# Attention step of an audio tower in another order: values one batch behind, projections two, both exponentials first

## The chip, the cores and the metric

The kernel runs on one core of one Trainium2 chip. The metric is the device time of one execution in microseconds. Several executions are timed and their median is taken; one more execution is profiled, and every number of the trace below is from that one.

## What is computed

The reference, cut to what matters: a tokenizer (a convolution and a projection, folded here into one matrix), one attention block with a residual, and a mixture of eight experts that each pick 512 tokens. The change touches the attention alone.

```python
h = tok(x)                                   # 16 batches, 128 tokens, 256 features
xh = layernorm(h)
q, k, v = project(xh)                        # 16 heads of 16; half of q and k is rotated (rope)
scores = einsum('bhqd,bhkd->bhqk', q, k) / sqrt(16)
att = softmax(where(causal, scores, -inf))
h = h + (einsum('bhqk,bhkd->bhqd', att, v) -> (b, t, c)) @ Wc
xf = layernorm(h).reshape(-1, 256)
probs = softmax(xf @ router_w + router_b)
G, idx = top_k(probs.T, 512)                 # eight experts, 512 tokens each
h = h + scatter_add(idx, (relu(xf[idx] @ w1 + b1) @ w2 + b2) * G)
```

## The kernel before, in words

**Stages.** After a start-up (weights loaded and folded, convolution, statistics) comes a loop over the 16 batches, one `step(b)` a batch, about 34 to 200 us into the span. Then the second normalisation and the router, the choice of tokens, and the experts. Precision is kept by splitting float32 values into a high and a low 16-bit part: three matmuls with parts stand for one.

**Engines and order.** Each engine (PE, ACT, DVE, POOL, and SP for DMA) has a program of its own, written by hand as `step` functions; the order of the calls in them is the order on the engine, and the engines meet only at semaphores. Nothing is scheduled by a planner. The middle steps stand in a hardware loop (`Fori`) of two steps.

**One step of batch b.** Names are those of the functions.
- PE: `scores_for_max(b, half)` computes the scores of eight heads (half 0 or 1) into the PSUM banks `ring[half]` (8 matmuls, and `masked`, 4 matmuls of 64 rows by 512 columns that add the causal mask). `xhat_t(n)` transposes the normalised features of batch n = b+2, `qk(n)` and `v(b+1)` project. `max_t` transposes the split row maxima. `scores_t(b, half)` computes the same scores again, transposed, with the negative row maximum added (16 matmuls and `masked`). `values(b-1, half)` multiplies the exponentials with v (24 matmuls), into the PSUM bank `tail`. `yn_t` and `out_proj` transpose the divided result and project it with Wc, in the same bank.
- DVE: `row_max(b, half)` reduces `ring[half]` to `negmax`, `split_max` splits `negmax` into `mst` (a cast, then a subtraction), `low_xT`, `rope(n)`, `split_qk(n)`, `low_v`, `norm1`, `divide(b-1)` (y by its denominator), `add_attention(b-1)` (residual), `stats`.
- ACT: `high_xT`, `save_qk`, `save_mT`, `high_v`, `high_q`, then `exp_high(b)` (the exponential of half 0 straight into the high copy `ph`), `exp(b, 0)` (the same into `pT`, float32), `save_ynT`, `exp(b, 1)`.
- `high_p` on DVE (L807) casts half 1 of `pT` into the high copy. POOL then makes `low_p(b, half)`, pT minus its high copy (L370), for both halves.
- SP: `transpose_parts(n)` transposes q and k of batch n by DMA, and `store_rows` writes the residual of a finished batch.

`negmax` lies in PSUM, in the bank `front` into which `xhat_t` writes, so that the first row maximum waits until `low_xT` has read that bank (L813). Lines of the wait and of the split:

```python
        negmax = front[:, 320:320 + H]
...
                    ve.wait_ge(xT_lo, min(b + 3, NB) if isinstance(b, int) else b + 3)
...
                cp(mst[:, :].rearrange("q (s c) -> q s c", s=2)[:, :, 0:H], both).then_inc(s_mhi, 1)
                ve.wait_ge(s_mhi, at(b, 1))
                tt(mst[:, :].rearrange("q (s c) -> q s c", s=2)[:, :, H:2 * H], both,
                   mst[:, :].rearrange("q (s c) -> q s c", s=2)[:, :, 0:H], ALU.subtract).then_inc(mst_ready, 1)
```

**The end of the stage.** In the last step DVE also runs `early_roots`: the statistics of 14 batches and their inverse square roots, 14 aggregates and 14 small instructions one behind the other. After it `low_p(15, 1)` runs on DVE, not on POOL.

Of the kernel before, what the change touches and what calls it, by code (L numbers as in the profile page):

```python
# [79 lines left out]
def build(nc, a, out, table):  # L80
    with ExitStack() as ctx:  # L81
# [65 lines left out]
        vv = [sb(f"vv{i}", [P, 2, H, DH + 1], F16) for i in range(2)]  # L147
        negmax = front[:, 320:320 + H]
# [288 lines left out]
        def _(pe):  # L437
# [72 lines left out]
            def masked(half, mask):  # L510

                for c, part in enumerate(sides):
                    for s, rows in enumerate(sides):
                        x = mm(ring[half][part, s * 512:(s + 1) * 512].rearrange("a (h b) -> a h b", h=4),
                               ident_bf[rows, rows], mask[rows, c, :].unsqueeze(1).to_broadcast([SLOT, 4, P]),
                               start=False, stop=True, skip_group_check=True)
                return x

            def scores_for_max(b, p, half):
                pe.wait_ge(exp_done[half], b)  # L520
                pe.wait_ge(qkT_in, at(16 * b, 16))
                for j in range(4):
                    i = 4 * half + j
                    for s, rows in enumerate(sides):
                        mm(ring[half][:, s * 512 + j * P:s * 512 + (j + 1) * P], qT[p][rows, i, :], kT[p][rows, i, :],
                           start=j == 0, stop=False, skip_group_check=True)
                masked(half, mask_qk).then_inc(S_ready[half], 1)
# [5 lines left out]
            def scores_t(b, p, half):  # L533
                if not half:
                    pe.wait_ge(mT_saved, at(b, 1))
                pe.wait_ge(row_maxed[half], at(b, 1))
                for left, right in ((kT[p], qT[p]), (pick, None)):
                    for j in range(4):
                        i = 4 * half + j
                        for s, rows in enumerate(sides):  # L540
                            mm(ring[half][:, s * 512 + j * P:s * 512 + (j + 1) * P], left[rows, i, :],
                               right[rows, i, :] if right else mT[rows, :], start=j == 0 and left is not pick, stop=False,
                               skip_group_check=True)
                masked(half, mask_kq).then_inc(T_ready[half], 1)
# [75 lines left out]
            v(0, 0)  # L620
            pe.wait_ge(h_saved, PAIRS - 1)
            pe.wait_ge(bf_ready, 1)
            pe.wait_ge(pick_ready, 1)
            step(0, 0, has_tail=False, has_conv=True)
            pe.wait_ge(ld_later, 16)
            step(1, 1)
            with pe.Fori(2, NB - 5, 2) as b:
                step(b, 0)
                step(b + 1, 1)
            step(NB - 4, 0)  # L630
            step(NB - 3, 1)
            step(NB - 2, 0, has_front=False)
            step(NB - 1, 1, has_front=False, has_v=False)
            values(NB - 1, 1, 0)
            values(NB - 1, 1, 1)
# [100 lines left out]
        def _(ve):  # L736
# [39 lines left out]
            def rope(b):  # L776
# [5 lines left out]
                x.then_inc(s_rot2, 1)  # L782
                ve.wait_ge(s_rot1, at(b, 1))
                ve.wait_ge(s_rot2, at(b, 1))
                tt(qk[:, :, DE:], rot1[:, :, :], rot2[:, :, :], ALU.add).then_inc(rope_done, 1)
# [31 lines left out]

            def split_max(b):
# [3 lines left out]
                both = negmax.unsqueeze(1).to_broadcast([P, 2, H])  # L822
# [24 lines left out]
            def step(b, p, has_front=True, has_v=True, has_tail=True, has_next=True, has_stats=True, has_conv=False,  # L847
                     has_root=False):
                n, o = at(b, 2), at(b, -1)
                if has_tail:  # L850
                    high_p(o)
                if has_front:
                    low_xT(n, p)
                row_max(b, 0)
                row_max(b, 1)
                split_max(b)
                if has_front:
                    rope(n)
                if has_tail:
                    divide(o)  # L860
                if has_front:
                    split_qk(n)
                if has_v:
                    low_v(at(b, 1), 1 - p)
# [10 lines left out]
                if has_stats:  # L875
                    stats(at(b, -2), s_stats2)
                if not has_v:
                    early_roots()
                if has_tail:
                    add_attention(o)  # L880
# [74 lines left out]
            rope(0)  # L955
# [5 lines left out]
            rope(1)  # L961
# [4 lines left out]
            step(0, 0, has_tail=False, has_stats=False, has_conv=True)  # L966
# [3 lines left out]
            step(1, 1, has_stats=False, has_root=True)  # L970
            with ve.Fori(2, NB - 5, 2) as b:
                step(b, 0)
                step(b + 1, 1)
            step(NB - 4, 0)
            step(NB - 3, 1, has_next=False)
            step(NB - 2, 0, has_front=False, has_next=False)
            step(NB - 1, 1, has_front=False, has_v=False, has_next=False)
# [9 lines left out]

            stats(NB - 2, s_stats2)
            high_p(NB - 1)
# [198 lines left out]
        def _(sc):  # L1188
# [15 lines left out]
            def high_v(b, p):  # L1204
                sc.wait_ge(v_ready, at(b, 1))
                sc.wait_ge(pv_done[1], at(b, -1))
                copy(vv[p][:, 0, :, 0:DH], v_ps[:, 0:C].rearrange("p (h d) -> p h d", d=DH)).then_inc(v_hi, 1)
# [49 lines left out]
            def step(b, p, has_front=True, has_v=True, has_tail=True, has_conv=False):  # L1257
                n, o = at(b, 2), at(b, -1)
                if has_front:
                    high_xT(n, p)  # L1260
                    save_qk(n)
                save_mT(b)
                if has_v:
                    high_v(at(b, 1), 1 - p)
# [4 lines left out]
                exp_high(b)  # L1269
                exp(b, 0)  # L1270
                if has_tail:
                    save_ynT(o)
                exp(b, 1)

# [41 lines left out]
            step(0, 0, has_tail=False, has_conv=True)  # L1316
            sc.wait_ge(ld_later, 16)
            sc.activation(wr_parts[:, 0, :, :], wr[:, :, :], ACT.Copy, scale=WSCALE).then_inc(wr_hi, 1)
            step(1, 1)
            with sc.Fori(2, NB - 5, 2) as b:  # L1320
                step(b, 0)
                step(b + 1, 1)
            step(NB - 4, 0)
            step(NB - 3, 1)
            step(NB - 2, 0, has_front=False)
            step(NB - 1, 1, has_front=False, has_v=False)
# [43 lines left out]
        def _(gp):  # L1370
# [23 lines left out]
            for i in range(2):  # L1394
# [7 lines left out]
            for i in range(2):  # L1402
# [125 lines left out]
```

## Time and profile before

| What | Value |
|---|---|
| Median of 3 runs | 472.38 us (471.66 to 473.86) |
| Profiled execution, its own time | 472.48 us |
| Its span, first to last instruction | 470.7 us |
| PE busy, share of the span | 370.8 us, 79% |
| DVE busy | 339.3 us, 72% |
| ACT busy | 223.2 us, 47% |
| POOL busy | 209.0 us, 44% |
| Mean granted clock of PE | 0.888 of full |

The span is the time from the first to the last instruction; what lies around it is 1.8 us. A busy share is a mean over stages with different limits: a step of the attention loop has to be read from its own rows. In a timeline each row has the start in us, the duration in us, the engine, the line, the operation with its output and inputs, how many instructions were merged, and, in brackets, the idle time before it and what ended it. Durations of matmuls overlap, so that the next group starts before the one ahead is over.

### The profile page before, as it was taken

The numbers are of one execution on the slowest core, as the hardware profiler recorded it, in microseconds if no ns is written. First come the engines' busy times: TensorE is split into PE (matmuls) and PEld (weight loads), VectorE is DVE, ScalarE is ACT, GpSimd is POOL, SyncE is SP. The second block draws the span as 40 slices with busy tenths as digits, with TensorE's granted clock in tenths as the row PEclk, the third lists the DMA queues.
The fourth block names the chain that finished last, engine by engine and source line by source line (L and its number), as shares of the span: only waits on it lengthen the run. The fifth ranks groups of instructions, "written<-read, shape, count | busy, mean of one in ns | idle before, by whom it ended". The sixth has DMA issues, their size and how long they took to land. (4 is left out here: it accounts for less than half of the span.)

```text
span 470.7 us, 10483 instructions
## 1 busy us (share of the span) xinstructions
PE 370.8 (79%) x3932; PEld 241.1 (51%) x3932; DVE 339.3 (72%) x756; ACT 223.2 (47%) x349; POOL 209.0 (44%) x158
## 2 busy tenths in 40 slices
PE   5978887887888887767233129999999999999993
PEld 3434555544555555445122014858585857676662
DVE  1889787877778886677899734868686868666641
ACT  2734444555444444413300016675849494949440
POOL 2301743334444333318920052667584838480613
PEclk9997999999999998756555557999999999999997
DMA  8929323223432222000050520182727364544303
GB/s 279 319 45 263 64 58 56 56 56 68 80 75 56 57 57 57 13 13 12 2 184 2 178 63 29 47 224 54 216 62 209 80 194 117 161 145 114 46 11 36
DMA packets 55601, 45.38 MB, mean 96 GB/s; under 512 B 35121, under 2 KB 51506, under 8 KB 54962
## 3 DMA queue, kind: packets, MB, share of 16 engines
q1 hardware_dynamic: 49426, 36.44, 27.5%
q0 software_dynamic: 6144, 8.52, 9.7%
q8 instruction: 20, 0.33, 0.3%
q14 instruction: 11, 0.09, 0.1%
HBM read 28.11 MB, written 8.45 MB: 78 GB/s over the span
## 5 line engine op out<-in xcount | busy, mean ns | idle before, releaser
L370 POOL TENSOR_TENSOR ph<-pT,ph 128x1024 f16<-128x1024 f32 x31 | 66.0, 2130 | 111.4 <-ACT pT L1229 101.7
L692 PE MATMUL ring<-qkT,wh 128*128 128x512 f16 x384 | 87.7, 387 | 1.4 <-DVE qkT L1144 1.4
L1384 POOL DMA_INDIRECT out<-parts,token_of x32 | 68.4, 2138 | 34.4 <-DVE parts L1160 30.1
L1377 POOL DMA_INDIRECT got<-token_rows,token_of x32 | 40.3, 1258 | 83.6 <-DVE token_of L1124 40.4
L1149 DVE TENSOR_TENSOR xwin<-pT,xwin 128x512 f16<-128x512 f32 x64 | 44.1, 691 | 39.2 <-ACT pT L1347 39.1
L1342 ACT ACTIVATE xwin<-ring,b1e 128x512 f16<-128x512 f32 x64 | 44.0, 687 | 57.3 <-PE ring L692 56.0
L692 PEld LDWEIGHTS ring<-qkT,wh 128*128 128x128 f16 x384 | 37.6, 99 | 45.9 <-issue 3.3
L1347 ACT ACTIVATE pT<-ring,b1e 128x512 f32<-128x512 f32 x64 | 43.5, 680 | 0.0
L711 PE MATMUL ring<-wh,xwin 128*128 128x256 f16 x384 | 43.2, 273 | 0.0
L711 PEld LDWEIGHTS ring<-wh,xwin 128*128 128x128 f16 x384 | 37.6, 98 | 4.4
L814 DVE TENSOR_REDUCE front<-ring 128x8 f32<-128x1024 f32 x32 | 37.8, 1226 | 1.9
L1229 ACT ACTIVATE pT<-ring,lift 128x1024 f32<-128x1024 f32 x32 | 35.6, 1117 | 0.0
L890 DVE SCALAR_TENSOR_TENSOR wh<-stage,wh 128x1024 f16<-128x1024 f32 x28 | 33.9, 1212 | 0.0
L568 PE MATMUL tail<-later,ynT 128*128 128x256 f32 x64 | 19.8, 436 | 17.8 <-ACT ynT L1190 17.8
L1249 ACT ACTIVATE wh<-stage 128x1024 f16<-128x1024 f32 x32 | 31.3, 1069 | 0.0
L656 PE MATMUL front<-reach,ones_bf 128*128 128x56 bf16 x160 | 10.9, 228 | 23.0 <-DVE reach L1054 23.0
L1190 ACT ACTIVATE qkT<-v_ps 128x512 f16<-128x512 f32 x8 | 4.8, 598 | 49.6 <-PE v_ps L680 49.6
L839 DVE TENSOR_TENSOR resid<-tail,resid 128x256 f32 (+1 forms) x16 | 6.8, 424 | 28.1 <-PE tail L568 28.0
L496 PE MATMUL qk_ps<-wqkv,xT 128*128 128x512 f16 x96 | 25.8, 409 | 1.1 <-ACT xT L1190 0.6
L553 PE MATMUL tail<-vv,ph 128*128 128x17 f16 x256 | 22.8, 173 | 2.9 <-DVE ph L370 1.5
L1201 ACT ACTIVATE qk<-qk_ps 128x256 f32<-128x256 f32 x16 | 6.2, 385 | 38.4 <-PE qk_ps L496 38.4
L553 PEld LDWEIGHTS tail<-vv,ph 128*128 128x128 f16 x256 | 20.2, 97 | 7.3 <-issue 5.3
(209 smaller groups left out, 797.6 us busy)
## 6 DMA issues: line engine op xcount, KB each, us to landing
stage<-in_w SPq DMA_DIRECT2D x16, 1024.0 KB, 6.5
stage<-in_wd SPq DMA_DIRECT2D x3, 1024.0 KB, 9.9
token_rows<-rows SPq DMA_DIRECT2D x1, 2112.0 KB, 7.9
out<-resid SPq DMA_DIRECT2D x16, 128.0 KB, 1.7
b<-in_b SPq DMA_DIRECT2D x1, 1024.0 KB, 18.1
later<-in_later SPq DMA_DIRECT2D x1, 777.0 KB, 16.1
xwin<-in_xwin SPq DMA_DIRECT2D x2, 384.0 KB, 8.8
early<-in_early SPq DMA_DIRECT2D x1, 644.0 KB, 12.8
```

The source lines that it names most:

```text
L370: e.tensor_tensor(ph[:, 1, h, :], pT[:, h, :], ph[:, 0, h, :], ALU.subtract).then_inc(p_lo[half], 1)
L553: mm(o, ph[:, 0, n, :], vv[p][:, 0, h, :], start=True, stop=False)
L692: x = mm(o, W1[p][i][:, k, f * P:(f + 1) * P], gT[j][:, k, :], start=n == 0, stop=n == len(split_terms) - 1)
L711: x = mm(o, hid[i][:, f, t * P:(t + 1) * P], W2[p][j][:, f, :], start=n == 0, stop=n == len(terms) - 1)
L814: ve.tensor_reduce(negmax[:, 8 * half:8 * half + 8], ring[half][:, :].rearrange("q (h k) -> q h k", h=8), AX.X, ALU.max, negate=True).then ...
L890: x = ve.scalar_tensor_tensor(lo, src, WSCALE, hi, ALU.mult, ALU.subtract)
L1149: tt(hid[1][:, f, :], relu[:, f % 4, :], hid[0][:, f, :], ALU.subtract).then_inc(hid_lo, 1)
L1229: sc.activation(flat(pT[:, 8 * half:8 * half + 8, :]), ring[half][:, :], ACT.Exp, bias=lift[:, :]).then_inc(exp_done[half], 1)
L1342: sc.activation(hid[0][:, f, :], h1, ACT.Relu, bias=bias, scale=1.0 / WSCALE).then_inc(hid_hi, 1)
L1347: sc.activation(relu[:, f % 4, :], h1, ACT.Relu, bias=bias, scale=1.0 / WSCALE).then_inc(relu_done, 1)
L1377: gp.indirect_dma_start(got[p][:, t, :], None, table, bass.IndirectOffsetOnAxis(ap=token_of[:, e, t:t + 1], axis=0)).then_inc(got_in, 16)
L1384: gp.indirect_dma_start(out_rows, bass.IndirectOffsetOnAxis(ap=token_of[:, e, t:t + 1], axis=0), contrib[:, t, :], None, compute_op=ALU.ad ...
```

## The change

**What it does.**
- PE: `values(b-1)` moves behind `scores_t` of the same half, `yn_t` and `out_proj` are now those of batch b-2 and stand ahead of `v` and behind `max_t`; `xhat_t` is that of batch b+3 and closes the step.
- ACT: the exponential into the high copy is gone. Both halves are exponentiated once, into `pT`, and both high copies are ACT copies from SBUF: `high_p(b, 0)` behind the two exponentials, `high_p(b-1, 1)` early in the next step. `save_ynT` is that of batch b-2.
- DVE: `high_p` is gone. `divide` is that of b-2 and opens the step, `low_xT` stands between the two row maxima, `rope` is cut into `rotate` and `join` with `add_attention(b-2)` between them.
- `negmax` moves from PSUM to SBUF and the wait of the first row maximum on `xT_lo` goes. `vv` has four buffers instead of two, and the loops are unrolled by four.
- `masked` writes only the 64 columns that its diagonal block needs in one of its two row blocks: two of four mask matmuls shrink to 4 x 64 columns.
- After the last step: `yn_t`, `out_proj`, `divide` and `add_attention` of batch 14 come with `early_roots` between the last two on DVE.

**How rows move on DVE.** One step inside the loop, before. `mst` is the split row maximum, `ring` the scores, `rot` and `qk` belong to `rope`, `rden` and `yn` to `divide`, `resid` to `add_attention`.

```order
L807 CAST ph<-pT 128x1024
L765 REGISTER_ALU
L766 TENSOR_TENSOR xT<-front,xT 128x256
L814 TENSOR_REDUCE front<-ring 128x8 x2
L823 CAST mst<-front 128x2x16
L825 TENSOR_TENSOR mst<-front,mst 128x2x16
L779 TENSOR_TENSOR rot<-qk_ps,early 128x256
L781 TENSOR_TENSOR rot<-qk_ps,early 128x128 x2
L785 TENSOR_TENSOR qk<-rot 128x32x8
L831 RECIPROCAL rden<-tail 128x16
L834 TENSOR_TENSOR yn<-tail,rden 128x256
```

The same place now.

```order
L814 REGISTER_ALU
L817 TENSOR_REDUCE negmax<-ring 128x8
L773 REGISTER_ALU
L774 TENSOR_TENSOR xT<-front,xT 128x256
L817 TENSOR_REDUCE negmax<-ring 128x8
L826 CAST mst<-negmax 128x2x16
L828 TENSOR_TENSOR mst<-negmax,mst 128x2x16
L787 TENSOR_TENSOR rot<-qk_ps,early 128x256
L789 TENSOR_TENSOR rot<-qk_ps,early 128x128 x2
L842 ISA
L842 TENSOR_TENSOR resid<-tail,resid 128x256
L795 TENSOR_TENSOR qk<-rot 128x32x8
```

The cast L807 of half 1 is gone, both inputs of the split (L826, L828) are `negmax` and `mst`, and the attention sum (L842) stands ahead of `join` (L795).

**How rows move on ACT.** The end of one step and the beginning of the next, before: `parts` is `high_q`, L1223 the exponential into the high copy, L1229 the exponentials into `pT`.

```order
L1190 ACTIVATE parts<-qk 128x32x16
L1223 ACTIVATE ph<-ring,lift 128x1024
L1229 ACTIVATE pT<-ring,lift 128x1024
L1234 REGISTER_ALU
L1190 ACTIVATE ynT<-tail 128x256
L1229 ACTIVATE pT<-ring,lift 128x1024
```

Now.

```order
L1216 REGISTER_ALU
L1195 ACTIVATE parts<-qk 128x32x16
L1234 ACTIVATE pT<-ring,lift 128x1024 x2
L1195 ACTIVATE ph<-pT 128x1024
L1198 REGISTER_ALU
L1195 ACTIVATE xT<-front 128x256
L1195 ACTIVATE ph<-pT 128x1024
```

The two exponentials (L1234) follow each other, the two copies `ph<-pT` stand behind them, one of them in the next step behind `high_xT`, and the transpose's copy to `ynT` no longer parts the exponentials.

**The diff, cut to its core.**

```diff
-        vv = [sb(f"vv{i}", [P, 2, H, DH + 1], F16) for i in range(2)]
-        negmax = front[:, 320:320 + H]
+        vv = [sb(f"vv{i}", [P, 2, H, DH + 1], F16) for i in range(4)]
+        negmax = sb("negmax", [P, H])
...
-            def masked(half, mask):
+            def masked(half, mask, whole):
                 for c, part in enumerate(sides):
+                    cols = slice(0, P) if c == whole else part
...
-            def step(b, p, has_front=True, has_v=True, has_tail=True, has_conv=False):
-                n, o = at(b, 2), at(b, -1)
+            def step(b, r, has_xhat=True, has_front=True, has_v=True, has_tail=True, has_out=True, has_conv=False):
+                p = r % 2
                 scores_for_max(b, p, 0)
+                scores_for_max(b, p, 1)
                 if has_front:
-                    xhat_t(n)
-                scores_for_max(b, p, 1)
-                if has_tail:
-                    values(o, 1 - p, 0)
-                if has_front:
-                    qk(n, p)
+                    qk(at(b, 2), p)
+                if has_out:
+                    yn_t(at(b, -2))
                 if has_v:
                     v(at(b, 1), 1 - p)
...
                 max_t(b)
+                if has_out:
+                    out_proj(at(b, -2))
+                scores_t(b, p, 0)
                 if has_tail:
-                    values(o, 1 - p, 1)
-                scores_t(b, p, 0)
+                    values(at(b, -1), (r - 1) % 4, 0)
                 scores_t(b, p, 1)
                 if has_tail:
-                    yn_t(o)
-                    out_proj(o)
+                    values(at(b, -1), (r - 1) % 4, 1)
+                if has_xhat:
+                    xhat_t(at(b, 3))
...
-            def high_p(b):
-                ve.wait_ge(exp_done[1], at(b, 1))
-                ve.wait_ge(pv_done[1], b)
-                cp(ph[:, 0, H // 2:, :], pT[:, H // 2:, :]).then_inc(p_hi[1], 1)
...
-                    ve.wait_ge(xT_lo, min(b + 3, NB) if isinstance(b, int) else b + 3)
...
+            def step(b, r, has_front=True, has_v=True, has_out=True, has_next=True, has_conv=False, has_root=False):
+                p, n, o = r % 2, at(b, 2), at(b, -2)
+                if has_out:
+                    divide(o)
+                row_max(b, 0)
                 if has_front:
                     low_xT(n, p)
-                row_max(b, 0)
                 row_max(b, 1)
                 split_max(b)
                 if has_front:
-                    rope(n)
-                if has_tail:
-                    divide(o)
+                    rotate(n)
+                if has_out:
+                    add_attention(o)
                 if has_front:
+                    join(n)
                     split_qk(n)
...
+            divide(NB - 2)
+            early_roots()
+            add_attention(NB - 2)
             stats(NB - 2, s_stats2)
-            high_p(NB - 1)
             low_p(ve, NB - 1, 1)
...
-            def exp_high(b):
-                sc.wait_ge(T_ready[0], at(b, 1))
-                sc.wait_ge(pv_done[0], b)
-                sc.activation(flat(ph[:, 0, 0:H // 2, :]), ring[0][:, :], ACT.Exp,
-                              bias=lift[:, :]).then_inc(p_hi[0], 1)
+            def high_p(b, half):
+                sc.wait_ge(exp_done[half], at(b, 1))
+                sc.wait_ge(pv_done[half], b)
+                h = slice(8 * half, 8 * half + 8)
+                copy(flat(ph[:, 0, h, :]), flat(pT[:, h, :])).then_inc(p_hi[half], 1)
...
                 if has_front:
                     high_xT(n, p)
+                if has_tail:
+                    high_p(at(b, -1), 1)
+                if has_front:
                     save_qk(n)
+                if has_out:
+                    save_ynT(at(b, -2))
+                if has_v:
+                    high_v(at(b, 1), (r + 1) % 4)
                 save_mT(b)
...
-                exp_high(b)
                 exp(b, 0)
-                if has_tail:
-                    save_ynT(o)
                 exp(b, 1)
+                high_p(b, 0)
```

## Rows read from the trace of the kernel before

**Rows 1.** Busy time by stretch: us, busy us of PE, PEld, DVE, ACT, POOL, clock, DMA.
```profile
56.00:188.00 132.00, 107.62 (x1707) 67.90 (x1703) 102.83 (x250) 65.19 (x111) 53.86 (x26) 0.99 0.31 63
```

**Rows 2.** Timeline of ACT: the exponentials into the high copy, batches 2 and 15.
```profile
62.70 1.10 ACT L1223 ACTIVATE ph<-ring,lift 128x1024 f16<-128x1024 f32 x1
...
197.69 1.11 ACT L1223 ACTIVATE ph<-ring,lift 128x1024 f16<-128x1024 f32 x1 [1.91 <-PE ring L514]
```

**Rows 3.** Timeline of PE, step of batch 13: start us, us, engine, line, what.
```profile
175.34 0.23 PE L531 MATMUL front<-ident_bf,mst 128*128 128x128 bf16 x1 [0.61 <-DVE mst L825]
...
175.44 0.17 PE L553 MATMUL tail<-vv,ph 128*128 128x17 f16 x1
...
176.12 0.40 PE L541 MATMUL ring<-qkT 64*128 64x128 f16 x8
...
177.01 0.40 PE L541 MATMUL ring<-qkT 64*128 64x128 f16 x8
...
179.58 1.13 PE L568 MATMUL tail<-later,ynT 128*128 128x256 f32 x4 [1.24 <-ACT ynT L1190]
...
180.64 0.40 PE L525 MATMUL ring<-qkT 64*128 64x128 f16 x8
```

**Rows 4.** Timeline of DVE, steps of batches 13 and 14.
```profile
171.86 0.42 DVE L766 TENSOR_TENSOR xT<-front,xT 128x256 f16<-128x256 f32 x1
...
172.42 2.36 DVE L814 TENSOR_REDUCE front<-ring 128x8 f32<-128x1024 f32 x2
...
174.87 0.19 DVE L823 CAST mst<-front 128x32 bf16<-128x32 f32 x1
...
176.11 0.43 DVE L785 TENSOR_TENSOR qk<-rot 128x256 f32<-128x256 f32 x1
...
180.75 0.42 DVE L839 TENSOR_TENSOR resid<-tail,resid 128x256 f32<-128x256 f32 x1 [1.86 <-PE tail L568]
...
181.09 0.98 DVE L807 CAST ph<-pT 128x1024 f16<-128x1024 f32 x1
```

**Rows 5.** Timeline of ACT, step of batch 13.
```profile
176.57 0.63 ACT L1190 ACTIVATE parts<-qk 128x512 f16<-128x512 f32 x1
...
177.13 1.11 ACT L1223 ACTIVATE ph<-ring,lift 128x1024 f16<-128x1024 f32 x1
...
178.15 1.11 ACT L1229 ACTIVATE pT<-ring,lift 128x1024 f32<-128x1024 f32 x1
...
179.41 1.13 ACT L1229 ACTIVATE pT<-ring,lift 128x1024 f32<-128x1024 f32 x1
```

**Rows 6.** Timeline of POOL, steps of batches 13 and 14.
```profile
171.81 2.12 POOL L370 TENSOR_TENSOR ph<-pT,ph 128x1024 f16<-128x1024 f32 x1 [0.63 <-DVE ph L807]
...
179.40 2.13 POOL L370 TENSOR_TENSOR ph<-pT,ph 128x1024 f16<-128x1024 f32 x1 [5.47 <-ACT pT L1229]
```

**Rows 7.** Timelines of DVE and of POOL in the step of batch 1.
```profile
44.26 2.13 POOL L370 TENSOR_TENSOR ph<-pT,ph 128x1024 f16<-128x1024 f32 x1 [24.04 <-ACT pT L1229]
...
46.00 0.42 DVE L968 SCALAR_TENSOR_TENSOR wr_parts<-later,wr_parts 128x16 f16<-128x16 f32 x1
...
46.35 0.68 DVE L807 CAST ph<-pT 128x1024 f16<-128x1024 f32 x1
```

**Rows 8.** Timelines of DVE and of POOL in the last step.
```profile
199.96 2.12 POOL L370 TENSOR_TENSOR ph<-pT,ph 128x1024 f16<-128x1024 f32 x1 [5.40 <-ACT pT L1229]
...
200.03 2.08 DVE L360 TENSOR_SCALAR newton<-newton 128x14 f32<-128x14 f32 x1
```

**Rows 9.** Costliest groups of the page: ACT's copies of weights from SBUF.
```profile
L1249 ACT ACTIVATE wh<-stage 128x1024 f16<-128x1024 f32 x32 | 31.3, 1069 | 0.0
```

**Rows 10.** Timeline of DVE at the end of the attention stage.
```profile
197.28 1.04 DVE L753 BATCH_NORM_AGGREGATE mv<-st 128x2 f32<-128x6 f32 x14
...
203.18 0.42 DVE L839 TENSOR_TENSOR resid<-tail,resid 128x256 f32<-128x256 f32 x1
...
206.89 0.26 DVE L831 RECIPROCAL rden<-tail 128x16 f32<-128x16 f32 x1 [0.91 <-PE tail L555]
```

More of the change, by code:

```diff
@@ L508, in _ @@
             sides = (slice(0, SLOT), slice(SLOT, P))
-            def masked(half, mask):
+            def masked(half, mask, whole):
                 for c, part in enumerate(sides):
+                    cols = slice(0, P) if c == whole else part
                     for s, rows in enumerate(sides):
-                        x = mm(ring[half][part, s * 512:(s + 1) * 512].rearrange("a (h b) -> a h b", h=4),
-                               ident_bf[rows, rows], mask[rows, c, :].unsqueeze(1).to_broadcast([SLOT, 4, P]),
+                        x = mm(ring[half][part, s * 512:(s + 1) * 512].rearrange("a (h b) -> a h b", h=4)[:, :, cols],
+                               ident_bf[rows, rows],
+                               mask[rows, c, cols].unsqueeze(1).to_broadcast([SLOT, 4, cols.stop - cols.start]),
                                start=False, stop=True, skip_group_check=True)
@@ L620, in _ @@
             v(0, 0)
+            xhat_t(2)
             pe.wait_ge(h_saved, PAIRS - 1)
@@ L623, in _ @@
             pe.wait_ge(pick_ready, 1)
-            step(0, 0, has_tail=False, has_conv=True)
+            step(0, 0, has_tail=False, has_out=False, has_conv=True)
             pe.wait_ge(ld_later, 16)
[L626 to L635, printed above, removed]
+            step(1, 1, has_out=False)
+            step(2, 2)
+            with pe.Fori(3, NB - 8, 4) as b:
+                for i in range(4):
+                    step(b + i, (3 + i) % 4)
+            for b in range(NB - 5, NB - 3):
+                step(b, b % 4)
+            step(NB - 3, 1, has_xhat=False)
+            step(NB - 2, 2, has_xhat=False, has_front=False)
+            step(NB - 1, 3, has_xhat=False, has_front=False, has_v=False)
+            yn_t(NB - 2)
+            out_proj(NB - 2)
+            values(NB - 1, 3, 0)
+            values(NB - 1, 3, 1)
             yn_t(NB - 1)
@@ L782, in rope, with join @@
                 x.then_inc(s_rot2, 1)
+            def join(b):
                 ve.wait_ge(s_rot1, at(b, 1))
@@ L821, in split_max @@
                 ve.wait_ge(mT_ready, b)
-                both = negmax.unsqueeze(1).to_broadcast([P, 2, H])
+                both = negmax[:, :].unsqueeze(1).to_broadcast([P, 2, H])
                 cp(mst[:, :].rearrange("q (s c) -> q s c", s=2)[:, :, 0:H], both).then_inc(s_mhi, 1)
@@ L874, in step @@
                     aggregate(range(EARLY, NB), first_stats, 2)
[L875 to L880, printed above, removed]
+                if has_out:
+                    stats(o, s_stats2)
             def expert_bias(e, p):
@@ L954, in _ @@
             ve.wait_ge(zeroed, 2)
-            rope(0)
+            rotate(0)
+            join(0)
             split_qk(0)
@@ L960, in _ @@
             conv_stats(2)
-            rope(1)
+            rotate(1)
+            join(1)
             conv_stats(3)
@@ L965, in _ @@
             conv_stats(4)
[L966 removed]
+            step(0, 0, has_out=False, has_conv=True)
             ve.wait_ge(wr_hi, 1)
@@ L969, in _ @@
                                     ALU.mult, ALU.subtract).then_inc(wr_lo, 1)
[L970 to L974, printed above, removed]
+            step(1, 1, has_out=False, has_root=True)
+            step(2, 2)
+            with ve.Fori(3, NB - 8, 4) as b:
+                for i in range(4):
+                    step(b + i, (3 + i) % 4)
+            for b in range(NB - 5, NB - 3):
+                step(b, b % 4)
             step(NB - 3, 1, has_next=False)
-            step(NB - 2, 0, has_front=False, has_next=False)
-            step(NB - 1, 1, has_front=False, has_v=False, has_next=False)
+            step(NB - 2, 2, has_front=False, has_next=False)
+            step(NB - 1, 3, has_front=False, has_v=False, has_next=False)
             def norm2(g, p):
@@ L1315, in _ @@
             high_q(1)
-            step(0, 0, has_tail=False, has_conv=True)
+            step(0, 0, has_tail=False, has_out=False, has_conv=True)
             sc.wait_ge(ld_later, 16)
             sc.activation(wr_parts[:, 0, :, :], wr[:, :, :], ACT.Copy, scale=WSCALE).then_inc(wr_hi, 1)
[L1319 to L1326, printed above, removed]
+            step(1, 1, has_out=False)
+            step(2, 2)
+            with sc.Fori(3, NB - 8, 4) as b:
+                for i in range(4):
+                    step(b + i, (3 + i) % 4)
+            for b in range(NB - 5, NB - 2):
+                step(b, b % 4)
+            step(NB - 2, 2, has_front=False)
+            step(NB - 1, 3, has_front=False, has_v=False)
+            high_p(NB - 1, 1)
+            save_ynT(NB - 2)
             save_ynT(NB - 1)
@@ L1391, in expert @@
                     add(e, p, t)
-            for i in range(2):
+            for i in range(4):
                 gp.memset(vv[i][:, :, :, :], 0.0)
@@ L1401, in _ @@
             gp.wait_ge(zeroed, 1)
-            for i in range(2):
+            for i in range(4):
                 x = gp.memset(vv[i][:, 0, :, DH], VSCALE)
```

22 lines of the change are left out of this document (8 added, 14 removed).

## The prediction

> **What bounds the kernel now.** I read four views, in this order: the busy time by stretch, the timeline of one attention step engine by engine, the same timeline at the few places where VectorE (DVE) and GpSimd (POOL) work at once, and the start and end of the attention stage. From 56 to 188 us no engine is full: PE is busy 107.6 of 132 us, DVE 102.8, ScalarE (ACT) 65.2 [rows 1]. The stage is a chain that goes round once a batch. The exponential into the high copy starts at 62.70 for batch 2 and at 197.69 for batch 15, 13 steps later: 134.99/13 = 10.38 us a step [rows 2]. The reader is to follow the chain in batch 13: scores for the exponentials (PE, 176.12), exponential into the high copy (177.13), exponential of half 0 (178.15), y transposed, exponential of half 1 (179.41), output projection (179.58), next scores (180.64), then on DVE the attention sum (180.75), the high copy of half 1 (181.09), the two row maxima (2.45 us from 172.42 to 174.87), the split of the maxima, and `max_t` on PE (175.34) [rows 3 to 5]. POOL has two low parts of 2.13 us in it, which nobody waits for long [rows 6].
>
> **The rows that decide.** The change puts POOL's two low parts back to back and puts `negmax` in SBUF, so the first thing to read is what a DVE instruction does while POOL is in a low part.
> - In the prologue an instruction of 16 elements with two SBUF inputs starts at 46.00 and takes 0.42; POOL's low part ends at 44.26 + 2.13 = 46.39, and the instruction at 46.42, 0.03 later [rows 7].
> - The Newton step of 14 elements at 200.03 takes 2.08 and ends 202.11; POOL's low part ends at 199.96 + 2.12 = 202.08: again 0.03 later [rows 8].
> - The cast of half 1 takes 0.68 at 46.35, when POOL's part is nearly over, but 0.98 at 181.09, where POOL's goes on to 181.53 [rows 4, 6, 7].
> - The row maxima (172.42, 1.18 each) and `low_xT` (171.86, 0.42) run under the low part of 171.81 to 173.93 and lose nothing; they read PSUM, and SBUF at most once [rows 4, 6].
>
> So a DVE instruction that reads SBUF with two inputs, or casts from SBUF, waits until POOL's low part is over. `split_max` is two such instructions once `negmax` lies in SBUF: a cast, then a subtraction with `negmax` and `mst` as inputs. Before, `negmax` was in PSUM.
>
> The Trainium skill (SBUF — State Buffer, Who interferes with whom) states the same for DVE and GpSimd: a cast in a two-port mode, or two SBUF inputs against a GpSimd instruction that reads SBUF, and whichever came first keeps the shared ports for its whole length. By that rule the change puts a wait into its own critical chain and the sum is the one below; if only casts were held, as a reader of the 0.98 row alone would say, one of the two instructions of `split_max` would still be held.
>
> **The change part by part.**
>
> *The loop.* Let R be the end of POOL's second low part, when `split_max` is let go. The held cast ends R+0.03 instead of 0.19 after its start, so `max_t`, which comes 0.47 after the cast's start (174.87 to 175.34), comes at R+0.31. The output projection now stands behind it: +0.10 (175.34 to 175.44), its sums are there 1.13 later and the attention sum on DVE 0.04 after that, R+1.58 (179.58 to 180.71 to 180.75) [rows 3, 4]. `join` follows at +0.34 (180.75 to 181.09), `high_q` on ACT at +0.46 (176.11 to 176.57), the exponential of half 0 at +0.56 (176.57 to 177.13): R+2.94 [rows 4, 5]. On PE `scores_t` of half 0 begins at R+0.41+1.06 = R+1.47, half 1 after 0.89 of its own and 0.68 of values (175.44 to 176.12), R+3.04, and its exponential 1.01 later, R+4.05 (176.12 to 177.13) [rows 3, 5]. The high copy of half 0 now stands behind both exponentials: +1.02, R+5.07 (177.13 to 178.15). As a copy from SBUF it costs 1.07, by the row of ACT's weight copies of the same shape [rows 9]: R+6.14. POOL starts 0.14 after its input (178.15 + 1.11 = 179.26 to 179.40), R+6.28, and needs 2 x 2.13: the next R is at **10.54**. Half 1's high copy (ACT, next step) ends near R+7.4, before POOL asks for it at R+8.4, so it is covered by the first low part. Where does `split_max` come in this? From the start of `scores_t`, PE has 0.89 + 0.68 + 0.89 + 0.68, the new `xhat_t` (0.37 by estimate, a group of two like those in the prologue) and the first scores (0.75, the 1.01 of `scores_t` less its second set of eight): 4.26. DVE has 2.45 for the maxima and 0.34 for `low_xT`: 7.05. That is R+8.52, inside POOL's 4.26 us (R+6.28 to R+10.54) with 2 us to spare on either side. Each step `split_max` is held some 2 us. 10.54 - 10.38 = +0.16 a step, 13 steps: **+2.0**.
>
> *What leaves the chain.* High copy of half 1 from DVE (0.91 of issue), the wait of the row maximum on `low_xT` (0.56 from 171.86 to 172.42 instead of 0.34), one of three ACT passes before half 1's exponential, y's transpose. All of it would gain; under R all of it is slack. That is why the step order buys nothing here.
>
> *Masks.* Half of the mask matmuls shrink from 512 to 256 columns. The four run side by side in 0.41, so the two long ones may well still set the time; 0 to 0.1 us each time, of which two a step lie in the chain: 0 to -2.6. I take 0, nearest to what four at once in 0.41 suggests, and keep -2.6 for the range. `vv` four deep, its memsets on an idle POOL, unrolling by four: 0, covered by the start-up loads and by the sequencers that run ahead; if code had to be waited for, 0.1 us a step by estimate, +1.3.
>
> *Start-up.* `xhat_t(2)` moves ahead of the first scores and the first row maximum no longer waits. Bound 0 to -2 (two steps, each at most the wait that goes and its `xhat_t`). I take **-1.0**.
>
> *The end.* Before, `early_roots` (14 aggregates in 1.04, then 14 small instructions) ran from 197.28, beside the last `scores_t`, and the last `divide` came at 206.89, 9.20 after the exponential's start at 197.69; the attention sum at 203.18 stood behind the roots already [rows 2, 10]. Now `early_roots` stands behind `divide(14)`, which needs `values` of batch 14, which stand behind the last `scores_t` of half 1. Counted from that exponential, at the slow clock of this stretch: half 1 done +2.4, values +3.2, roots begin +3.6, aggregates to +4.7. POOL's last low part begins there too (exponential +2.4, copy +3.5 to +4.5) and holds the first root instruction until +6.8. Thirteen more at 0.21 (estimate from 2.8 us of such rows) make +9.6, attention sum and statistics +10.7, the low part on DVE +11.9, values and `divide` +12.6. **+3.4**, between 0.5 (if the roots pass POOL and cover half) and 5.
>
> **Sum:** 472.5 (the profiled execution's own time; the median of the three is 472.38) + 2.0 - 1.0 + 3.4 = **476.9 us**. The forecast's own range is 473.5 to 481: masks and a smaller end down, 0.2 us a step of extra spacing and the larger end up.
>
> **Rivals.**
> 1. *The split is not held* (other side). If DVE gets in between POOL's two low parts with both instructions, or so small an instruction isn't held, the step is what PE and DVE need from `scores_t` to `scores_t`: 7.05 + 0.47 + 0.10 + 1.06 = 8.68, and 0.7 less in the last two steps. 472.5 - 1.0 - 13 x 1.70 - 1.4 + 3.4 = **451.4**. It decides from the point at which `split_max` gets through within 0.5 us of the second maximum. For it: the split would be asked for within 0.1 us of the seam between the two low parts (R+8.41 and R+8.52). Against it: both instructions need the gap, 0.41 us long, and nothing holds POOL back at the seam; and the 16 elements of rows 7 were held.
> 2. *Half held.* The cast slips through at the seam and only the subtraction is held: it ends R+0.03, `max_t` comes 0.22 earlier, 13 x 0.22 = 2.9 less, and with an end of +2.6 the time is **473.2**, no difference that shows.
> 3. *More than this*: the unrolled code or a POOL start later than 0.14 adds 0.3 a step on the loop: **481**.
> No row here shows who wins at such a seam.
>
> **Chances.** A measurement of this kernel tells 0.5% (2.4 us) from nothing. Forecast 0.55, rival 1 0.22, rival 2 0.17, rival 3 0.06. Slower by over 0.5%: forecast (less a tenth of it that lands near 474) and rival 3, 0.55. Within: rival 2 and that tenth, 0.20. Faster: rival 1 and a few lucky ends, 0.25. The range must take in half of rival 1 to leave out no more than 2 in 10: 451 to 481.
>
> **What would show it.** Right: exponentials of half 0 every 10.5 us; the cast of `split_max` at about 2 us instead of 0.19, ending 0.03 after a POOL low part; POOL's low parts back to back, 4.3 us in one piece; DVE's row maxima long done when `max_t` runs; `early_roots` after the last `values`, its first instruction about 2 us long. Wrong: a cast of 0.19 and steps under 9 us (rival 1), with PE nearly without gaps; or a cast of 0.19 followed by a subtraction of 2 us (rival 2). If steps are 10.5 but the cause is a wait of PE for `qkT`, or of `exp` for POOL's `p_lo`, my price was luck.

## The result and the profile after

The changed kernel takes **479.88 us** (median of 4 runs, 478.3 to 483.12) against 472.04 us of the kernel before (4 runs). The ratio is 1.0167, with a 95% interval of 1.0108 to 1.0226: slower by 7.8 us. Its profiled execution took 480.19 us with a span of 478.4.

One step of the attention loop in the timeline of the changed kernel, all engines, with the columns as before (start us, duration us, engine, line, what); between these rows others are left out:

```profile
120.55 4.21 POOL L370 TENSOR_TENSOR ph<-pT,ph 128x1024 f16<-128x1024 f32 x2 [6.15 <-ACT ph L1195]
...
121.66 1.22 DVE L817 TENSOR_REDUCE negmax<-ring 128x8 f32<-128x1024 f32 x1
...
122.96 1.83 DVE L826 CAST mst<-negmax 128x32 bf16<-128x32 f32 x1
...
124.83 0.19 DVE L828 TENSOR_TENSOR mst<-negmax,mst 128x32 bf16<-128x32 f32 x1
...
125.07 0.23 PE L533 MATMUL front<-ident_bf,mst 128*128 128x128 bf16 x1 [1.80 <-DVE mst L828]
...
125.14 1.08 PE L570 MATMUL tail<-later,ynT 128*128 128x256 f32 x4
...
126.37 0.42 DVE L842 TENSOR_TENSOR resid<-tail,resid 128x256 f32 x1 [0.62 <-PE tail L570]
...
126.71 0.41 DVE L795 TENSOR_TENSOR qk<-rot 128x256 f32<-128x256 f32 x1
...
127.24 0.63 ACT L1195 ACTIVATE parts<-qk 128x512 f16<-128x512 f32 x1 [1.62 <-DVE qk L795]
...
127.75 0.40 PE L543 MATMUL ring<-qkT 64*128 64x128 f16 x8
...
127.78 2.10 ACT L1234 ACTIVATE pT<-ring,lift 128x1024 f32<-128x1024 f32 x2
...
129.77 1.05 ACT L1195 ACTIVATE ph<-pT 128x1024 f16<-128x1024 f32 x1
...
130.90 4.21 POOL L370 TENSOR_TENSOR ph<-pT,ph 128x1024 f16<-128x1024 f32 x2 [6.15 <-ACT ph L1195]
```

The reader should follow POOL first. Its two low parts are now one piece of 4.21 us, from 120.55 to 124.76. DVE's second row maximum is over at 122.88; the cast of `split_max` (L826) starts at 122.96 and takes 1.83 us, up to 124.79, 0.03 us behind POOL. Before, the same cast took 0.19 [rows 4]. Only then come the subtraction, `max_t` at 125.07, the output projection, the attention sum, `join`, `high_q`, the exponentials at 127.78, the copy into the high part at 129.77, and POOL again at 130.90. PE waits 1.60 to 1.93 us for the subtraction in every step of the loop, 1.80 in this one. The exponentials come every 10.35 us (65.46 for batch 2 to 179.32 for batch 13, 11 steps), before every 10.40 [rows 2 for the first].

The page names the cast too. Of the costliest groups, and with the columns of the page (count, busy us, mean ns, idle before):

```profile
L1195 ACT ACTIVATE ph<-pT 128x1024 f16<-128x1024 f32 x32 | 33.4, 1053 | 0.0
...
L826 DVE CAST mst<-negmax 128x32 bf16<-128x32 f32 x16 | 23.6, 1475 | 1.4
```

16 casts of 32 elements cost 23.6 us, and the copies that ACT took over 1.05 us each.

Where the time went, from the timelines of both kernels (the exponential is ACT's first of the batch, into the high copy before, into `pT` now):

| Stretch | Before, us | Now, us | Difference |
|---|---|---|---|
| Start of the span to the first scores of batch 0 | 33.98 | 35.12 | +1.14 |
| First scores to the exponential of batch 2 | 28.72 | 30.34 | +1.62 |
| Batch 2 to batch 13, 11 steps | 114.43 | 113.86 | -0.57 |
| Batch 13 to batch 15, 2 steps | 20.56 | 23.52 | +2.96 |
| Exponential of batch 15 to the division of batch 15 | 9.49 | 11.88 | +2.39 |
| That division to the end | 263.52 | 263.68 | +0.16 |
| Span | 470.7 | 478.4 | +7.7 |

The first line is hardly the change's: in the profiles of the kernels below that keep the changed order it is 33.25 to 33.74. The loop itself is 0.6 us shorter, not longer: what the new order takes out of its chain and what the hold puts in nearly cancel. Three stretches lose, and each has its rows.

The start, timelines of POOL, DVE and PE in step 1:

```profile
45.84 4.21 POOL L370 TENSOR_TENSOR ph<-pT,ph 128x1024 f16<-128x1024 f32 x2 [23.96 <-ACT ph L1195]
...
46.55 1.45 DVE L969 SCALAR_TENSOR_TENSOR wr_parts<-later,wr_parts 128x16 f16<-128x16 f32 x1
...
47.92 1.21 DVE L817 TENSOR_REDUCE negmax<-ring 128x8 f32<-128x1024 f32 x1
...
49.05 0.41 DVE L774 TENSOR_TENSOR xT<-front,xT 128x256 f16<-128x256 f32 x1
...
49.52 1.04 PE L496 MATMUL qk_ps<-wqkv,xT 128*128 128x512 f16 x2 [2.30 <-DVE xT L774]
```

POOL's first piece begins at 45.84. The split of the router weights, 16 elements with two SBUF inputs, comes 0.7 us into it and takes 1.45 us, to 0.05 behind the seam of the two low parts. The row maximum stands behind it, and `low_xT` behind that, for which PE waits 2.30 us. Before, the same split came at the end of POOL's part and took 0.42 [rows 7].

The last two steps, timelines of POOL, DVE and PE in the one of batch 14, and behind them the busy time of a stretch (us, busy us of PE, PEld, DVE, ACT, POOL, clock, DMA share, GB/s):

```profile
182.62 4.20 POOL L370 TENSOR_TENSOR ph<-pT,ph 128x1024 f16<-128x1024 f32 x2 [6.13 <-ACT ph L1195]
...
184.30 0.48 DVE L826 CAST mst<-negmax 128x32 bf16<-128x32 f32 x1
...
184.81 2.05 DVE L828 TENSOR_TENSOR mst<-negmax,mst 128x32 bf16<-128x32 f32 x1
...
186.92 0.29 PE L533 MATMUL front<-ident_bf,mst 128*128 128x128 bf16 x1 [3.44 <-DVE mst L828]
...
187.01 2.02 PE L570 MATMUL tail<-later,ynT 128*128 128x256 f32 x4
...
188.96 0.61 PE L543 MATMUL ring<-qkT 64*128 64x128 f16 x8
```

```profile
186.00:192.00 6.00, 5.08 (x65) 3.59 (x65) 2.01 (x5) 1.39 (x2) 0.82 (x1) 0.50 0.06 22
```

Here there is no `low_xT`, so the cast is asked for at 184.30, before the seam of POOL's two parts (half of 4.20 behind 182.62, 184.72). It gets in there, and the subtraction is held for the whole second low part, 2.05 us. PE has nothing to do for 3.44 us. Behind that its output projection takes 2.02 us where it takes 1.08 in the loop, and the first `scores_t` 0.61 instead of 0.40: the granted clock from 186 to 192 us is 0.50, the lower of its two levels (1.2 GHz). From `max_t` to the first exponential it is now 3.69 us (186.92 to 190.61) and 3.61 in the last step (199.23 to 202.84), in the loop 2.71 (125.07 to 127.78), and from that exponential to the second of batch 14 2.18 where the loop has 1.00. These three differences are 3.1 us, and the two steps are 2.8 longer than two of the loop (23.52 against 2 x 10.35). So what they lose against the loop of the same kernel, they lose to PE's clock, and not to a later `max_t`: from exponential to `max_t` the step of batch 14 has 7.60 us (179.32 to 186.92) where the loop has 7.64.

Against the kernel before, the clock alone is not the difference, for it fell there too, behind a shorter wait. A row of PE and a stretch of that kernel, in the step of batch 14:

```profile
184.91 0.29 PE L531 MATMUL front<-ident_bf,mst 128*128 128x128 bf16 x1 [1.49 <-DVE mst L825]
```

```profile
184.00:188.00 4.00, 3.09 (x59) 2.43 (x61) 2.13 (x8) 1.25 (x3) 0.28 (x1) 0.60 0.00 1
```

There the step of batch 14 has less work than one of the loop, and `max_t` comes 7.78 us after the exponential (177.13 to 184.91) where the loop has 8.55 (166.79 to 175.34). That makes up for the clock, and the last two steps are 10.28 each. In the changed kernel the hold keeps `max_t` where it is in the loop, so that nothing makes up for it, and the output projection, 0.94 us longer at the low clock, now stands between `max_t` and the exponential.

The end, timelines of POOL and DVE:

```profile
206.56 2.12 POOL L370 TENSOR_TENSOR ph<-pT,ph 128x1024 f16<-128x1024 f32 x1 [7.44 <-ACT ph L1195]
...
206.81 1.90 DVE L351 TENSOR_SCALAR var<-mv 128x14 f32<-128x14 f32 x1
...
211.46 0.42 DVE L842 TENSOR_TENSOR resid<-tail,resid 128x256 f32<-128x256 f32 x1
...
214.72 0.42 DVE L837 TENSOR_TENSOR yn<-tail,rden 128x256 f32<-128x256 f32 x1
```

The first of the root instructions is held 1.7 us by POOL's last low part, the attention sum follows at 211.46, behind the roots, and the last division at 214.72.

### The profile page after: what moved, and what is told of

Read it like the earlier page. It is cut to its first block and busy times, and to the rows that moved or that the text cites. A ratio compares the mean times of both kernels' runs of the same rounds, so it can differ in the third digit from the quotient of the medians.

```text
span 478.4 us, 10434 instructions
## 1 busy us (share of the span) xinstructions
PE 372.3 (78%) x3932; PEld 241.5 (50%) x3932; DVE 352.3 (74%) x740; ACT 236.8 (49%) x365; POOL 209.1 (44%) x162
## 5 line engine op out<-in xcount | busy, mean ns | idle before, releaser
L817 DVE TENSOR_REDUCE negmax<-ring 128x8 f32<-128x1024 f32 x32 | 38.8, 1219 | 2.6 <-PE ring L515 2.5
L1234 ACT ACTIVATE pT<-ring,lift 128x1024 f32<-128x1024 f32 x32 | 34.5, 1106 | 10.1 <-PE ring L515 9.8
L1195 ACT ACTIVATE ph<-pT 128x1024 f16<-128x1024 f32 x32 | 33.4, 1053 | 0.0
L496 PE MATMUL qk_ps<-wqkv,xT 128*128 128x512 f16 x96 | 27.5, 413 | 5.3 <-DVE xT L774 2.3
L533 PE MATMUL front<-ident_bf,mst 128*128 128x128 bf16 x16 | 3.8, 238 | 29.4 <-DVE mst L828 29.4
L826 DVE CAST mst<-negmax 128x32 bf16<-128x32 f32 x16 | 23.6, 1475 | 1.4
```

The source lines that it names most:

```text
L817: ve.tensor_reduce(negmax[:, 8 * half:8 * half + 8], ring[half][:, :].rearrange("q (h k) -> q h k", h=8), AX.X, ALU.max, negate=True).then ...
L1195: return sc.activation(dst, src, ACT.Copy)
L1234: sc.activation(flat(pT[:, 8 * half:8 * half + 8, :]), ring[half][:, :], ACT.Exp, bias=lift[:, :]).then_inc(exp_done[half], 1)
```

## The experiments

All times are medians, ratios are against the kernel before, run beside.

**1. `negmax` in PSUM again, the rest as changed.**

```diff
-        negmax = sb("negmax", [P, H])
+        negmax = ring[0][:, 0:H]
...
-                if not half:
+                if half:
+                    ve.wait_ge(row_maxed[0], at(b, 1))
+                else:
                     ve.wait_ge(mst_ready, b)
```

The second row maximum waits for the first, because `negmax` now lies in the ring buffer that the first one reads.

> The changed kernel with negmax in PSUM again (the first 16 columns of ring 0, which nobody uses between the first row maximum and scores_t), everything else as changed. Theory (split_max is held by POOL's low parts because it reads SBUF): cast and subtraction 0.19 each, loop step 8.7 us instead of 10.35, last two steps some 3 us shorter each, 455 us, clearly faster than the kernel before. Rival (the step is bound by the chain exponentials, high copy, low parts, and the hold is only a symptom): step stays at 10.3, 478 to 480 us. Rival (negmax in PSUM brings a wait of its own): cast 0.19 but step over 9.5.

454.36 us, ratio 0.9602 (0.9574 to 0.9631). From its timeline:

```profile
110.91 4.21 POOL L370 TENSOR_TENSOR ph<-pT,ph 128x1024 f16<-128x1024 f32 x2 [4.78 <-ACT ph L1197]
...
113.33 0.19 DVE L828 CAST mst<-ring 128x32 bf16<-128x32 f32 x1
...
113.56 0.19 DVE L830 TENSOR_TENSOR mst<-ring,mst 128x32 bf16<-128x32 f32 x1
...
113.80 0.23 PE L533 MATMUL front<-ident_bf,mst 128*128 128x128 bf16 x1 [0.17 <-DVE mst L830]
...
116.51 2.10 ACT L1236 ACTIVATE pT<-ring,lift 128x1024 f32<-128x1024 f32 x2
```

POOL's piece lies where it lay, around the split, from 110.91 to 115.12. The cast asks at the same place and takes 0.19, `max_t` comes 0.47 after it, and the step is 8.73 us (63.60 to 159.63 over 11 steps; this step 8.73). The idle time of PE before `max_t` is 0.17 instead of 1.80. The last two steps take 17.54 us (159.63 to 177.17) instead of 23.52, the 3 us a step that were expected, although the last one still runs at a granted clock of 0.50 (173.5 to 178 us), behind a wait of PE of 2.16 us. So where `negmax` lies decides over 25 us under the same order of work.

**2. The kernel before with `negmax` in SBUF.**

```diff
-        negmax = front[:, 320:320 + H]
+        negmax = sb("negmax", [P, H])
```

> The kernel before with negmax in SBUF and nothing else. Theory: in that order the split comes at 174.87, 0.9 us after POOL's second low part has ended at 173.93, so nothing is held: cast and subtraction 0.19, step 10.4, 472 us, no difference. Rival (a split from SBUF is slow by itself or negmax in SBUF costs elsewhere): cast or subtraction longer, step over 10.5, 474 us or more.

472.29 us, ratio 0.9994 (0.9972 to 1.0015); cast 0.18, subtraction 0.19, step 10.39 (62.24 to 176.56 over 11). A split from SBUF costs nothing where POOL is not in a low part. The cost comes from the two edits together.

**3. POOL waits for the split, `negmax` stays in SBUF.**

```diff
             low_p(gp, 0, 0)
+            gp.wait_ge(mst_ready, 2)
             low_p(gp, 0, 1)
...
                 low_p(gp, b, 0)
+                gp.wait_ge(mst_ready, b + 2)
                 low_p(gp, b, 1)
```

> The changed kernel with negmax left in SBUF, but POOL's low part of half 1 waits until split_max of the next batch is done (mst_ready). Theory (the hold is by POOL being in a low part when the split is asked for, and not by where negmax lies): the first low part is over 0.1 us before the split is asked for, so cast and subtraction take 0.19, step 8.8, 455 to 457 us. Rival (an SBUF source in this order is slow by itself, or DVE's maxima are): cast near 1.8, step 10.4. Rival (the first low part still holds the cast by a tenth or two): step 9.0.

459.88 us, ratio 0.9729 (0.9695 to 0.9764). The changed kernel's own data, addresses and instructions but for one wait, so only POOL's second low part at another time:

```profile
115.86 2.13 POOL L370 TENSOR_TENSOR ph<-pT,ph 128x1024 f16<-128x1024 f32 x1 [4.05 <-ACT ph L1195]
...
118.27 0.18 DVE L826 CAST mst<-negmax 128x32 bf16<-128x32 f32 x1
...
118.48 0.19 DVE L828 TENSOR_TENSOR mst<-negmax,mst 128x32 bf16<-128x32 f32 x1
...
118.75 2.13 POOL L370 TENSOR_TENSOR ph<-pT,ph 128x1024 f16<-128x1024 f32 x1 [0.77 <-DVE mst L828]
...
120.36 0.80 DVE L795 TENSOR_TENSOR qk<-rot 128x256 f32<-128x256 f32 x1
```

Cast and subtraction take 0.18 and 0.19. The step is 9.09 (67.01 to 166.98 over 11), not 8.8: `join` (L795), with two SBUF inputs, falls into the part that was moved, and takes 0.80 instead of 0.41, to 121.16, 0.28 behind POOL's 120.88. That is near the 9.0 of the second rival, but its reason did not occur, since the cast is not held. My price was off by this second hold, and by the start: from the first scores to the exponential of batch 2 it is 33.51 us (33.50 to 67.01) instead of 30.34. In its trace POOL's small root instructions stand behind the part that waits and begin at 54.29 instead of 50.13, and DVE waits 2.36 us for their result. What the theory says, that POOL holds the split and not the place of `negmax` by itself, is shown.

**4. `early_roots` ahead of `divide(14)`.**

```diff
-            divide(NB - 2)
             early_roots()
+            divide(NB - 2)
```

> The changed kernel with early_roots ahead of divide(14) instead of behind it. Theory (the roots and their wait on POOL's last low part lie on the path at the end): the distance from the last exponential of half 0 to the last division falls from 11.9 to about 9.5 us, 477.5 us in all. Rival (the end waits for PE at the slow clock): no change, 480.

478.13 us, ratio 1.0121 (1.0095 to 1.0147). The distance from the exponential of batch 15 to its division is 10.99 (201.68 to 212.67), not 11.88 and not 9.5. It repeats: 11.91 in experiment 5, where the roots stand as in the changed kernel, and 10.96 in experiment 6, where they stand as here. The whole times do not tell the two kernels apart (478.05 to 480.03 here, 478.3 to 483.12 for the changed one); the distance does. In the timeline of DVE the root instruction is no longer held, and what comes last before the end is PE:

```profile
202.18 0.17 DVE L351 TENSOR_SCALAR var<-mv 128x14 f32<-128x14 f32 x1
...
209.40 0.42 DVE L842 TENSOR_TENSOR resid<-tail,resid 128x256 f32<-128x256 f32 x1 [3.58 <-PE tail L570]
...
212.67 0.42 DVE L837 TENSOR_TENSOR yn<-tail,rden 128x256 f32<-128x256 f32 x1
```

The attention sum waits 3.58 us for PE's output projection. Of the 2.4 us, 0.9 is the roots. The 1.5 left are not explained: this wait is the longest one of DVE there, and what of it is the change's I did not take apart.

**5. The split of the router weights behind step 1.**

```diff
+            step(1, 1, has_out=False, has_root=True)
             ve.wait_ge(wr_hi, 1)
             ve.scalar_tensor_tensor(wr_parts[:, 1, :, :], wr[:, :, :], WSCALE, wr_parts[:, 0, :, :],
                                     ALU.mult, ALU.subtract).then_inc(wr_lo, 1)
-            step(1, 1, has_out=False, has_root=True)
```

> The changed kernel with the 16-element split of the router weights on DVE behind step 1 instead of ahead of it. Theory (it was held 1.25 us by POOL's first low part, in front of the row maximum, and cost the clock too): exponential of batch 2 comes 1.3 to 2 us earlier after the first scores, 478.3 us. Rival (roots on POOL set the start): no change, 480.

478.39 us, ratio 1.0116 (1.0088 to 1.0145). First scores to the exponential of batch 2: 28.36 (33.49 to 61.85) instead of 30.34, and the split takes 0.17 at 53.34. Of these 2.0 us, 1.2 are there at `max_t` of batch 1 (15.31 after the first scores instead of 16.51), about the length of the hold; another 0.7 come by its exponential, where a group of `scores_t` takes 0.40 at the higher clock instead of 0.61. Here too the stretch tells more than the whole time (477.1 to 480.52). The rival, that POOL's roots set the start, is out, though DVE now waits 1.21 us for their result.

**6. All three together**, `negmax` in PSUM, roots first, router split later; its edit is the diffs of experiments 1, 4 and 5:

> The three mends together: negmax in PSUM, early_roots ahead of divide(14), the router split behind step 1. Theory (three holds by POOL's low parts, which add up): 454.4 less 1 to 1.5 for the end and 1 to 2 for the start, 451.5 us, loop step 8.7. Rival (once the loop is short, the roots on POOL set the second step whatever DVE does): start gains nothing, 453.

452.17 us (6 runs, 450.37 to 453.22), ratio 0.9566 (0.9536 to 0.9596): the best version, 20 us faster than the kernel before, 28 faster than the changed one. First scores to batch 2's exponential 28.01 against 30.06 in experiment 1; exponential of batch 15 to the division 10.96 (174.86 to 185.82) against 12.59. So the start gains 2.05 us, and the rival of the expectation, that it gains nothing, is out. Against experiment 1 the whole gains 2.2 us, less than these two (3.7); the two were not run beside each other, and in their profiles what follows the last division is 1.1 us longer here (264.0 against 262.8).

**7. The smaller masks alone**, on the kernel before:

```diff
                 for c, part in enumerate(sides):
+                    cols = slice(0, P) if c == whole else part
...
-                               ident_bf[rows, rows], mask[rows, c, :].unsqueeze(1).to_broadcast([SLOT, 4, P]),
+                               ident_bf[rows, rows],
+                               mask[rows, c, cols].unsqueeze(1).to_broadcast([SLOT, 4, cols.stop - cols.start]),
```

> The kernel before with the smaller masks alone. Theory (the four mask matmuls run side by side and the two long ones set the time): step 10.4, 472.0 us. Rival (the time goes by columns): up to 0.1 us less a call, two calls a step in the chain, 469.5 us.

472.00 us, ratio 0.9999 (0.9976 to 1.0023). No difference.

**8. The version of experiment 6 with whole masks**, the same diff read backwards:

> The kernel with all three mends, but with the masks of the kernel before. There PE has no gap left in the loop, so all four mask calls of a step would show. Theory: as e5, within 0.5 us. Rival (time by columns): 4 calls x 0.085 us x 14 steps, 4.8 us more than e5.

453.26 us, ratio 0.9586 (0.9557 to 0.9616); the intervals of 6 and 8 overlap, and the 4.8 us of the rival are not there. One stretch of the loop of each, first with the small masks, then with whole ones (us, busy us of PE, PEld, DVE, ACT, POOL, clock, DMA share, GB/s):

```profile
66.00:140.00 74.00, 72.30 (x1110) 44.88 (x1109) 62.35 (x162) 50.66 (x86) 37.00 (x18) 1.00 0.36 74
```

```profile
66.00:140.00 74.00, 72.39 (x1128) 45.12 (x1127) 62.12 (x162) 51.06 (x86) 36.43 (x18) 1.00 0.36 74
```

PE is busy 97.7% of the stretch in the one and 97.8% in the other, and a group of four masks takes 0.41 in both. The step is 8.71 us in both (61.75 to 157.56 and 61.15 to 156.97). Where PE is full, half the columns in half the mask matmuls buy nothing that these runs can show.

## Why the prediction came out as it did

- **The mechanism, right.** The cast of `split_max` waits for POOL's piece and ends 0.03 us behind it, in every step of the loop; experiments 1, 2 and 3 turn it off in three ways, and show that it takes `negmax` in SBUF and POOL's part over the split together. The Trainium skill (SBUF — State Buffer, Who interferes with whom) says that a DVE instruction with at most one SBUF input, outside the modes that use two ports, does not contend with GpSimd; experiment 1 agrees, with a cast and a subtraction of 0.19 each under the same low parts once `negmax` lies in PSUM.
- **The loop, +0.16 a step forecast, measured -0.05 (10.35 against 10.40).** The term had the wrong sign, by 0.2 us a step, though the chain held link by link: against R = 124.76, `max_t` +0.31 (forecast 0.31), attention sum +1.61 (1.58), exponential +3.02 (2.94), high copy +5.01 (5.07), POOL +6.14 (6.28), and 4.21 for the piece instead of 4.26. Of the 0.14 before POOL, 0.06 is that the copy starts earlier, 0.02 that it is shorter (1.05 instead of 1.07), and 0.06 that POOL starts 0.08 after its input and not 0.14.
- **The last two steps, +0.16 each forecast, measured +1.5 each.** What failed here: I took them as two more steps of the loop. PE stood 3.44 and 4.09 us before each `max_t` and came back at 1.2 GHz, which the kernel before also did behind 1.49 and 2.16 us, and these steps have less work, which in the kernel before brings `max_t` 0.8 us earlier and here, under the hold, brings nothing.
- **The start, -1.0 forecast, measured +1.6.** The sign was wrong. I had the held 16-element instruction in hand [rows 7], as proof of the mechanism, and did not ask what holds it now: POOL's piece begins where it stands, and it is held 1.45 instead of 0.42, with the row maximum behind it. Experiment 5 gives 2.0 us back, so without it the start would have been -0.4.
- **The end, +3.4 forecast, measured +2.4.** The second exponential came 1.6 us after the first (202.84 to 204.43) and not 2.4, for PE was back at the higher clock by then; from there the links follow as listed, each 0.7 to 1.0 us early. Roots held, as said, but experiment 4 shows only 0.9 of the 2.4 to be theirs; with the roots out of the way DVE waits 3.58 us for the output projection.
- **The masks, 0, right**, and the start-up loads 0.
- **Rival 1** is the kernel of experiment 1: 451.4 was its price, 454.36 was measured, and its step 8.68 against 8.73. **Rival 2**, cast through at the seam and subtraction held, is what happens in the last two steps; it brings `max_t` to 0.10 us behind POOL's piece instead of 0.31, the 0.2 us that it was priced at. **Rival 3** named 481, nearest of all to what was measured, but for a reason that did not occur: it lengthens the loop, and the loop is not longer.

The sum was 4.4 us over the profiled execution and 7.7 came. Of the 3.3 missing, the start is 2.6, the last two steps 2.6, the loop -2.3 and the end -1.0, which makes 1.9; the first scores, 1.1 later in this one profile, and 0.2 behind the attention stage are the rest.

So the direction was right, and the hold that the forecast names is in every step, but that the time lies inside the forecast's own range (473.5 to 481) is in part luck. That range was opened upwards for wider steps and a longer end. Neither came; the start and the last two steps, priced at -1.0 and +0.3, brought +1.6 and +3.0 instead. And the loop, where the split is held in every step, is 0.6 us shorter than the loop before: what the hold costs there is what the new order gains without it (8.73 us a step in experiment 1).

## What to carry to other kernels

Before a small tensor is moved from PSUM to SBUF, or work between ScalarE, VectorE and GpSimd is reordered, lay the GpSimd instructions over the timeline and look at every VectorE instruction under them that reads SBUF with two inputs or copies from SBUF: a 0.2 us instruction there costs what is left of the GpSimd one, and of two long GpSimd instructions back to back the seam lets through only what waits already. If such an instruction lies in the critical chain, give it a PSUM source or move the GpSimd work, and see what falls under the moved work next. A reorder that removes work from a chain gains only after its new longest wait is gone: the same order was 8 us slower with one tensor in SBUF and 18 us faster with it in PSUM.

## What the runs showed of the hardware that I had not expected

- At the seam between two low parts of POOL the instruction of DVE that already waits gets in, and one that comes a little later does not: the cast asked for at 184.30 ended at 184.78, 0.06 after the seam at 184.72 (half of the 4.20 us piece); that asked for at 122.96, 0.3 after the seam at 122.66, waited for the whole second part. In experiment 4 the cast of batch 14 comes only 0.07 behind the seam (half of 4.20 behind 182.09, 184.19) and is held for the whole second part as well:

```profile
182.09 4.20 POOL L370 TENSOR_TENSOR ph<-pT,ph 128x1024 f16<-128x1024 f32 x2 [7.12 <-ACT ph L1195]
...
184.26 2.06 DVE L826 CAST mst<-negmax 128x32 bf16<-128x32 f32 x1
```

- A held instruction ends less than its own length behind POOL, as if it were not held from its start: `join` ended 0.28 us behind POOL and not 0.41, the cast of 32 elements 0.03 behind it and not 0.19, and the large cast of the kernel before 0.54 behind it (181.09 + 0.98 against 179.40 + 2.13) and not its 0.68 [rows 4, 6, 7]. Some 0.13 to 0.16 us of each seem to pass beforehand.
- Mask matmuls of 64 rows with 256 columns for half of them take the same 0.41 us for four as with 512 columns for all.
